# Attention over a graph on one core: the fp32 one-hots of the next chunk move in front of VectorE's wait for the gathered rows

## The chip, the cores and the metric

One core of a Trainium2 chip. The metric is the device time of one execution in microseconds; lower is better.

## The reference

The inputs are 12500 nodes with 256 features (`x`), 200000 edges (`src`, `dst`, sorted by `dst`), edge attributes that the result does not use, and weights of two graph attention layers with 4 heads of 64 channels.

```python
def _gat_layer(h_in, W, a_s, a_d, b, src, dst, n):
    h = (h_in @ W).reshape(n, Hh, Cc)
    alpha_s = jnp.sum(h * a_s, axis=-1)
    alpha_d = jnp.sum(h * a_d, axis=-1)
    e = jax.nn.leaky_relu(alpha_s[src] + alpha_d[dst], 0.2)
    m = jax.lax.stop_gradient(jax.ops.segment_max(e, dst, num_segments=n))
    ex = jnp.exp(e - m[dst])
    alpha = ex / jax.ops.segment_sum(ex, dst, num_segments=n)[dst]
    out = jax.ops.segment_sum(h[src] * alpha[:, :, None], dst, num_segments=n)
    return out.reshape(n, Hh * Cc) + b
```

Every node also gets an edge to itself. The whole is `x + gelu(layer1(gelu(layer0(relu(layernorm(x))))))`.

## The kernel before

A first stage normalizes the nodes and writes, for each node, a row of 264 fp32 numbers (per head 64 channels and two logits) into a table in HBM. Then each of the two layers runs over the edges in **chunks** of 14 x 128 = 1792 edges, 112 chunks in a layer. One chunk is one step. Layer 0 writes the table that layer 1 gathers from; layer 1 writes the output.

What happens to a chunk, in the order of its work:

- SP loads its edge data (`edge`, L353), its destinations broadcast to all partitions (`dst_b`, L358), marks of runs (`mark`, L362), in the second layer rows of x for the residual (`x_row`, L368), and the nodes' own rows (`self_row`, L376).
- GpSimd gathers the rows of the chunk's source nodes with 14 indirect DMAs of 128 rows each (L502) into one of four buffers `G`. It waits for the matmuls of the chunk that used the buffer four chunks ago and for the edge data, and for nothing else.
- VectorE takes the logits out of the rows (`take_values`, L835, which waits for the landing of all 14), finds a running maximum per destination by scans over the free axis (`scan_runs`, L843 and L845) and, with two transposes of TensorE in between (L1089, L1090), over the partitions (`scan_partitions`, L865 to L872, ends in `carry`). TensorE turns the carry back (`carries_back`, L1096 and L1097). `logits_of_edges` (L916, L921) and `falls` (L925 to L941) make the exponents; `falls` waits for the transposes of the carry. ScalarE takes the exponentials (L599).
- In the next step VectorE multiplies the rows by their weights in three parts (`weigh`, L829: 4, 3 and 3 of the 14 slots), ScalarE the last 4 slots (L572). TensorE sums the weighted rows per node with 14 matmuls (`sum_up`, L1107): the stationary operand is an fp32 one-hot of each slot, 128 edges by 128 nodes, which VectorE makes with one comparison of 1792 elements per partition (`one_hots_of_edges`, L851; two buffers, by the chunk's parity). The comparison reads `iota_f` and `dloc`, both in SBUF. It waits for `dloc` of its chunk (made at L794) and for the sums of the chunk two earlier, which read the same buffer.
- In the step after that, the node's shares and means (`node_shares`, `node_means`), Gelu, and in layer 0 the next table's rows; in layer 1 the residual (`residual`, L967) a step later still, and the stores.

Each engine runs one hand-written order through a software pipeline of four stages. A step's body gets four chunks: `after` (the newest, whose rows are landing), `now` (being weighed and summed), `before` (shares and means) and `earlier` (output). On VectorE the body is `dve_body` (L969). In it, `one_hots_of_nodes` and `logit_parts` of `after` come first, then the first weighing of `now`, the residual of `earlier`, then `take_values` with its wait, the other two weighings with the scans between them, and the rest. TensorE's body (`pe_body`, L1137) has the sums of `now` in four parts, with `ends_to_rows` behind the first part, the next table's rows behind the second (layer 0 alone), and `carries_back` behind the third. SP issues `x_row` for a later chunk once the residual has freed its buffer (L366).

Of the kernel before, what the change touches and what calls it, by code (L numbers as in the profile page):

```python
# [17 lines left out]
def wide(ap, axis, n):  # L18

    shape = list(ap.shape)  # L20
    return ap.unsqueeze(axis).broadcast_to(shape[:axis] + [n] + shape[axis:])


def two_layer_graph_attention(nc, x, src, dst, edge_attr, W0, a_src0, a_dst0, b0, W1, a_src1, a_dst1, b1, out):
# [35 lines left out]
    with ExitStack() as ctx:  # L60
# [587 lines left out]
        def _(dve):  # L648
# [141 lines left out]
            def one_hots_of_nodes(t):  # L790

                dve.wait_ge(s["edge_landed"][t.u], t.landed(16))
                dve.wait_ge(s["onehot_ready"], t.done(1))
                nc.vector.tensor_scalar(dloc[:], edge[t.u][:, E_DST, :], steps[:, F_BASE, bass.ds(t.k, 1)], None, ALU.subtract  # L794
                                        ).then_inc(s["dloc_ready"], 1)
                dve.wait_ge(s["onehotT_ready"], t.done(1))
                nc.vector.tensor_scalar(node[:], node_f[:], steps[:, F_BASE, bass.ds(t.k, 1)], None, ALU.add).then_inc(s["node_ready"], 1)
                dve.wait_ge(s["run_ready"], t.done(1))
                nc.vector.tensor_copy(turn[:, 0:H * PITCH].rearrange("p (h t) -> p h t", t=PITCH)[:, :, 1:SLOTS],
                                      wide(edge[t.u][:, E_TURN, 1:SLOTS], 1, H)).then_inc(s["turn_ready"], 1)  # L800
                dve.wait_ge(s["carry_ready"], t.done(1))
                nc.vector.tensor_copy(runs[:, 0:1], runs[:, P:P + 1]).then_inc(s["prior_ready"], 1)
                dve.wait_ge(s["dst_landed"][t.half], (t.i * 2 + t.u // 2) * 16 + 16)
                dve.wait_ge(s["node_ready"], t.done(0))
                dve.wait_ge(s["ad_done"], t.done(2))
                nc.vector.tensor_scalar(onehotT[t.half][:].rearrange("d t e -> d (t e)"), dst_b[t.half][:], node[:, 0:1], None, ALU.is_equal  # L806
                                        ).then_inc(s["onehotT_ready"], 1)

            def logit_parts(t):

                of = logits_of(t.u)
                dve.wait_ge(s["self_landed"][t.u], t.landed(16))
                dve.wait_ge(s["ad_done"], t.done(1))
                nc.vector.tensor_copy(logit_p[:, 0], of).then_inc(s["part0_ready"], 1)
                dve.wait_ge(s["part0_ready"], t.done(0))
                nc.vector.tensor_tensor(logit_r[:], of, logit_p[:, 0], ALU.subtract).then_inc(s["rest_ready"], 1)
                dve.wait_ge(s["rest_ready"], t.done(0))
                nc.vector.tensor_copy(logit_p[:, 1], logit_r[:]).then_inc(s["part1_ready"], 1)
                dve.wait_ge(s["part1_ready"], t.done(0))
                nc.vector.tensor_tensor(logit_p[:, 2], logit_r[:], logit_p[:, 1], ALU.subtract).then_inc(s["parts_ready"], 1)  # L820

            def weigh(t, part):
                t0, t1 = PARTS[part]
                if part == 0:
                    dve.wait_ge(s["w_ready"], t.done(0))
                    nc.vector.tensor_tensor(G4[t.u][:, :, :, C + 1].rearrange("p t h -> p h t"), G4[t.u][:, :, :, C].rearrange("p t h -> p h t"),
                                            value[:, 1, :, 0:SLOTS], ALU.mult).then_inc(s["wmax_ready"], 1)
                rows = G[t.u][:, t0:t1, :].rearrange("p t (h c) -> p (t h) c", h=H)
                nc.vector.tensor_tensor(rows[:, :, 0:C], rows[:, :, 0:C], rows[:, :, C:C + 1].broadcast_to([P, (t1 - t0) * H, C]), ALU.mult  # L829
                                        ).then_inc(s["weighted"][part], 1)  # L830

            def take_values(t):
                dve.wait_ge(s["landed"][t.u], t.landed(16 * SLOTS))
                dve.wait_ge(s["pre_ready"], t.done(1))
                nc.vector.tensor_copy(value[:, 0, :, 0:SLOTS], G4[t.u][:, :, :, C].rearrange("p t h -> p h t")).then_inc(s["value_ready"], 1)  # L835

            def scan_runs(t):
                flat = value[:, 0].rearrange("p h t -> p (h t)")
                size = H * PITCH
                dve.wait_ge(s["value_ready"], t.done(0))  # L840
                dve.wait_ge(s["turn_ready"], t.done(0))
                dve.wait_ge(s["rowT_done"], t.done(1))
                nc.vector.tensor_tensor_scan(ahead[:].rearrange("p h t -> p (h t)"), turn[:, 0:size], flat, 0.0, ALU.add, ALU.max  # L843
                                             ).then_inc(s["ahead_ready"], 1)
                nc.vector.tensor_tensor_scan(behind[:].rearrange("p h t -> p (h t)")[:, ::-1], turn[:, 1:size + 1][:, ::-1], flat[:, ::-1],  # L845
                                             0.0, ALU.add, ALU.max).then_inc(s["behind_ready"], 1)

            def one_hots_of_edges(t):
                dve.wait_ge(s["dloc_ready"], t.done(0))
                dve.wait_ge(s["sum_done"], t.done(2))  # L850
                nc.vector.tensor_tensor(onehot[t.half][:], wide(iota_f[:], 1, SLOTS), wide(dloc[:], 2, P), ALU.is_equal  # L851
                                        ).then_inc(s["onehot_ready"], 1)

            def run_maxima(t):
                dve.wait_ge(s["ahead_ready"], t.done(0))
                dve.wait_ge(s["behind_ready"], t.done(0))
                dve.wait_ge(s["known_ready"], t.done(1))
                nc.vector.tensor_tensor(run_max[:], ahead[:], behind[:], ALU.max).then_inc(s["run_ready"], 1)
# [55 lines left out]
            def logits_of_edges(t):  # L914
                dve.wait_ge(s["ad_done"], t.done(0))
                nc.vector.tensor_reduce(of_node[:].rearrange("p k h t -> p (k h) t"),  # L916
                                        bank[0][:, 0:SLOTS * 6 * H].rearrange("p (t q a) -> p a t q", q=3, a=2 * H),
                                        AX.X, ALU.add).then_inc(s["of_node_ready"], 1)
                dve.wait_ge(s["of_node_ready"], t.done(0))
                dve.wait_ge(s["run_ready"], t.done(0))  # L920
                nc.vector.tensor_tensor(known[:], run_max[:, :, 0:SLOTS], of_node[:, 0], ALU.max).then_inc(s["known_ready"], 1)  # L921
# [40 lines left out]
            def residual(t):  # L962
                if t.L == 1:
                    dve.wait_ge(s["x2_landed"][t.u], t.r * 16 + (t.at // NB) * 16 + 16)
                    dve.wait_ge(s["act_ready"], t.done(0))
                    dve.wait_ge(stored, t.k * 16 + 16)
                    nc.vector.tensor_tensor(y_out[:], act_o[t.half][:], x_row[t.u][:], ALU.add).then_inc(s["y_ready"], 1)  # L967

            def dve_body(earlier, before, now, after):  # L969
                if after:  # L970
                    one_hots_of_nodes(after)
                    logit_parts(after)
                if now:
                    weigh(now, 0)
                if earlier:
                    residual(earlier)
                if after:
                    take_values(after)
                if now:
                    weigh(now, 1)  # L980
                if after:
                    scan_runs(after)
                if now:
                    weigh(now, 2)
                if after:
                    one_hots_of_edges(after)
                    run_maxima(after)
                    scan_partitions(after)
                if before:
                    node_shares(before)  # L990
                if after:
                    logits_of_edges(after)
                    falls(after)
                if before:
                    node_means(before)

            pipeline(nc.vector, dve_body)
            dve.wait_ge(tail_landed, 32)
            nc.vector.tensor_tensor(tail_y[:], tail_a[:], tail_x[:], ALU.add).then_inc(tail_ready, 1)  # L999
# [185 lines left out]
```

## Time and profile before

| what | value |
| --- | --- |
| median of 3 runs | 4526.45 us (4523.82 to 4527.35) |
| profiled execution, its own time | 4532.11 us |
| its span | 4530.1 us |
| GpSimd busy | 3339.6 us, 74% of the span |
| VectorE busy | 3265.9 us, 72% |
| TensorE matmul busy | 2872.7 us, 63% |
| ScalarE busy | 2220.9 us, 49% |
| DMA | 660.18 MB, 146 GB/s mean |

The times of a timeline are microseconds from the start of the span. An engine's idle time stands in brackets behind the instruction that followed it, with what ended it; "issue" means that the engine waited for nothing that the profile shows. The first chunk of the first layer is gathered from 210.9 us on, the first of the second layer from 2349.4 us on, and the last gather of all is issued at 4487.9 us. A line number is that of the listing above. In a line, POOL is GpSimd, DVE VectorE, PE TensorE, ACT ScalarE and SP SyncE.

### The profile page before, as it was taken

The numbers are of one execution on the slowest core, as the hardware profiler recorded it, in microseconds if no ns is written. First come the engines' busy times: TensorE is split into PE (matmuls) and PEld (weight loads), VectorE is DVE, ScalarE is ACT, GpSimd is POOL, SyncE is SP. The second block draws the span as 40 slices with busy tenths as digits, with TensorE's granted clock in tenths as the row PEclk, the third lists the DMA queues.
The fourth block names the chain that finished last, engine by engine and source line by source line (L and its number), as shares of the span: only waits on it lengthen the run. The fifth ranks groups of instructions, "written<-read, shape, count | busy, mean of one in ns | idle before, by whom it ended". The sixth has DMA issues, their size and how long they took to land. (4 is left out here: it accounts for less than half of the span.)

```text
span 4530.1 us, 66823 instructions
## 1 busy us (share of the span) xinstructions
PE 2872.7 (63%) x12054; PEld 2017.1 (45%) x12054; DVE 3265.9 (72%) x12161; ACT 2220.9 (49%) x6943; POOL 3339.6 (74%) x3209
## 2 busy tenths in 40 slices
PE   4756666666666666666646666656665666666665
PEld 3534444444444444444434444434444444444443
DVE  5567777777777777777756777777777777777776
ACT  2535555555555555555543444444444444444444
POOL 3277777777777777777757777777777777777774
PEclk9967777777787777777767777777777777777777
DMA  4545555555555555555535555555555555555553
GB/s 142 182 132 141 146 142 143 142 142 142 142 143 141 142 142 142 142 142 142 142 105 144 154 154 154 152 153 151 153 152 154 152 153 153 153 154 154 154 152 104
DMA packets 333406, 660.18 MB, mean 146 GB/s; under 512 B 100251, under 2 KB 199663, under 8 KB 333261
## 3 DMA queue, kind: packets, MB, share of 16 engines
q0 software_dynamic: 154224, 437.69, 37.1%
q1 hardware_dynamic: 128952, 172.16, 12.0%
q10 hardware_dynamic: 50198, 50.01, 3.3%
q14 instruction: 24, 0.20, 0.0%
q8 instruction: 8, 0.13, 0.0%
HBM read 596.92 MB, written 62.65 MB: 146 GB/s over the span
## 5 line engine op out<-in xcount | busy, mean ns | idle before, releaser
L502 POOL DMA_INDIRECT rows_all<-table,edge x3136 | 3283.1, 1047 | 998.1 <-issue 998.1
L1107 PE MATMUL bank<-rows_all,onehot 128*128 128x264 f32 x6272 | 2183.5, 508 | 121.5 <-DVE rows_all L829 117.9
L1107 PEld LDWEIGHTS bank<-rows_all,onehot 128*128 128x128 f32 x6272 | 1529.3, 254 | 507.5 <-issue 168.5
L572 ACT ACTIVATE rows_all<-rows_all 128x64 f32<-128x64 f32 x3584 | 876.5, 333 | 0.1
L585 ACT ACTIVATE share<-node_d 128x8 f32<-128x8 f32 x224 | 46.7, 208 | 1655.6 <-DVE node_d L912 1655.6
L835 DVE COPY value<-rows_all 128x56 f32<-128x56 f32 x224 | 49.4, 221 | 978.8 <-DMA rows_all<-table,edge 978.8
L829 DVE TENSOR_TENSOR rows_all<-rows_all 128x768 f32<-128x768 f32 (+1 forms) x672 | 694.2, 1033 | 0.0
L1080 PE MATMUL bank<-logit_p,onehotT 128*128 128x24 bf16 x3136 | 118.3, 180 | 576.1 <-DVE onehotT L806 407.3
L851 DVE TENSOR_TENSOR onehot<-iota_f,dloc 128x1792 f32<-128x1792 f32 x224 | 458.0, 2044 | 0.0
L608 ACT ACT_TABLE_LOAD x224 | 287.4, 1283 | 339.4 <-issue 199.0
L1080 PEld LDWEIGHTS bank<-logit_p,onehotT 128*128 128x128 bf16 x3136 | 101.0, 103 | 672.3 <-DVE onehotT L806 483.6
L1089 PE MATMUL bank<-ident,ahead 128*4 128x128 f32 x224 | 69.0, 308 | 506.7 <-DVE ahead L843 506.7
L1117 PE MATMUL bank<-total,heir 128*128 128x264 f32 x448 | 164.4, 451 | 315.2 <-DVE heir L947 257.3
L1089 PEld LDWEIGHTS bank<-ident,ahead 128*4 128x4 f32 x224 | 18.4, 82 | 644.5 <-DVE ahead L843 644.5
L585 ACT ACT_TABLE_LOAD x222 | 284.8, 1283 | 4.0
L1117 PEld LDWEIGHTS bank<-total,heir 128*128 128x128 f32 x448 | 69.9, 196 | 400.3 <-DVE total L946 400.1
L594 ACT ACTIVATE own_part<-self_row,share 128x64 f32<-128x64 f32 x896 | 239.2, 357 | 0.0
L590 ACT ACTIVATE old_part<-bank,share 128x65 f32<-128x65 f32 x896 | 208.2, 316 | 9.6
L958 DVE SCALAR_TENSOR_TENSOR mean_o<-summed,inv,bias 128x64 f32<-128x64 f32 x896 | 195.6, 281 | 7.9
L1133 PE MATMUL bank<-w_ext,act_oT 128*128 128x264 f32 x448 | 160.3, 493 | 0.9 <-ACT act_oT L580 0.9
L806 DVE TENSOR_SCALAR onehotT<-dst_b,node 128x1792 bf16<-128x1792 int16 x224 | 151.1, 675 | 0.1
L1133 PEld LDWEIGHTS bank<-w_ext,act_oT 128*128 128x128 f32 x448 | 118.1, 264 | 33.3 <-ACT act_oT L580 1.6
(167 smaller groups left out, 3326.3 us busy)
## 6 DMA issues: line engine op xcount, KB each, us to landing
dst_b<-dst_row SPq DMA_DIRECT2D x224, 448.0 KB, 4.4
rows_all<-table,edge POOLq DMA_INDIRECT x3136
self_row<-table SPq DMA_DIRECT2D x224, 132.0 KB, 2.4
table<-row ACTq DMA_DIRECT2D x112, 132.0 KB
x_row<-in_x_dram SPq DMA_DIRECT2D x112, 128.0 KB, 2.8
out_dram<-y_out ACTq DMA_DIRECT2D x112, 128.0 KB
act_pad<-act_o ACTq DMA_DIRECT2D x112, 128.0 KB
table<-row POOLq DMA_DIRECT2D x24, 528.0 KB, 3.4
```

The lines of the kernel that those rows point to most:

```text
L502: nc.gpsimd.indirect_dma_start(out=G[u][:, j, :], out_offset=None, in_=table[L][0:N, :], in_offset=bass.IndirectOffsetOnAxis(ap=index[:, j ...
L572: last = nc.scalar.activation(G4[t.u][:, j, h, 0:C], G4[t.u][:, j, h, 0:C], ACT.Copy, scale=G4[t.u][:, j, h, C:C + 1])
L585: nc.scalar.activation(share[:], node_d[:], ACT.Exp).then_inc(s["share_ready"], 1)
L590: last = nc.scalar.activation(old_part[:, h, :], bank[5][:, h * HW:h * HW + C + 1], ACT.Copy, scale=share[:, 1, h:h + 1])
L594: last = nc.scalar.activation(own_part[:, h, :], self_row[t.u][:, h * HW:h * HW + C], ACT.Copy, scale=share[:, 0, h:h + 1])
L608: nc.scalar.activation(act_o[t.half][:], mean_o[:], ACT.Gelu).then_inc(s["act_ready"], 1)
L829: nc.vector.tensor_tensor(rows[:, :, 0:C], rows[:, :, 0:C], rows[:, :, C:C + 1].broadcast_to([P, (t1 - t0) * H, C]), ALU.mult).then_inc(s[ ...
L851: nc.vector.tensor_tensor(onehot[t.half][:], wide(iota_f[:], 1, SLOTS), wide(dloc[:], 2, P), ALU.is_equal).then_inc(s["onehot_ready"], 1)
L1080: last = nc.tensor.matmul(bank[0][:, j * w:(j + 1) * w], onehotT[t.half][:, j, :], logit_p[:].rearrange("d q k h -> d (q k h)"), start=Tru ...
L1107: last = nc.tensor.matmul(bank[3 + t.half][:, 0:ROW], onehot[t.half][:, j, :], G[t.u][:, j, :], start=(j == 0), stop=(j == SLOTS - 1))
L1117: nc.tensor.matmul(bank[5][:, 0:ROW], heir[:], total[:].rearrange("p h c -> p (h c)"), start=True, stop=True).then_inc(s["old_done"], 1)
L1133: last = nc.tensor.matmul(bank[7][:, 0:ROW], act_oT[:, j, :], w_ext[:, 1, j, :], start=(j == 0), stop=(j == KC - 1))
```

## The change

`one_hots_of_edges(after)` is called ahead of `take_values(after)`, behind the first weighing of `now` and the residual of `earlier`; it stood behind the third weighing. Nothing else is touched: the same instruction with the same two waits, at another place in VectorE's order.

```diff
--- before.py
+++ after.py
@@ -975,6 +975,7 @@
                 if earlier:
                     residual(earlier)
                 if after:
+                    one_hots_of_edges(after)
                     take_values(after)
                 if now:
                     weigh(now, 1)
@@ -983,7 +984,6 @@
                 if now:
                     weigh(now, 2)
                 if after:
-                    one_hots_of_edges(after)
                     run_maxima(after)
                     scan_partitions(after)
                 if before:
```

## Rows read from the trace of the kernel before

**Rows 1.** The page, costliest groups: busy us, mean ns of one, idle time before, releaser.

```profile
L502 POOL DMA_INDIRECT rows_all<-table,edge x3136 | 3283.1, 1047 | 998.1 <-issue 998.1
...
L851 DVE TENSOR_TENSOR onehot<-iota_f,dloc 128x1792 f32<-128x1792 f32 x224 | 458.0, 2044 | 0.0
```

**Rows 2.** Windows of the two layers, the gathers of L502 alone: length, GpSimd busy.

```profile
205.00:2309.00 2104.00, 1620.57 (x1568) 0.77 0.51 142
2350.00:4500.00 2150.00, 1661.41 (x1568) 0.73 0.55 152
```

**Rows 3.** Timeline, a second-layer step from take_values: start us, us.

```profile
3305.00 0.21 DVE L835 COPY value<-rows_all 128x56 f32<-128x56 f32 x1 [4.21 <-DMA rows_all<-table,edge]
3305.12 0.95 DVE L829 TENSOR_TENSOR rows_all<-rows_all 128x768 f32<-128x768 f32 x1
3305.33 1.56 POOL L502 DMA_INDIRECT rows_all<-table,edge  x1 [0.30 <-issue]
3305.99 0.28 DVE L843 TENSOR_TENSOR_SCAN ahead<-turn,value 128x60 f32<-128x60 f32 x1
...
3307.20 0.95 POOL L502 DMA_INDIRECT rows_all<-table,edge  x1 [0.31 <-issue]
3307.21 2.04 DVE L851 TENSOR_TENSOR onehot<-iota_f,dloc 128x1792 f32<-128x1792 f32 x1
3308.45 1.63 POOL L502 DMA_INDIRECT rows_all<-table,edge  x1 [0.30 <-issue]
...
3310.17 0.41 DVE L872 TENSOR_TENSOR carry<-runs,mark 4x256 f32<-4x256 f32 x1
```

**Rows 4.** Line L502, whole run: shortest, median and longest gather in ns.

```profile
L502 POOL DMA_INDIRECT rows_all<-table,edge x3136: 942/946/2716, 210.9 to 4487.9; - x196
```

**Rows 5.** The same timeline, head of the next step up to its take_values.

```profile
3318.16 1.22 DVE L829 TENSOR_TENSOR rows_all<-rows_all 128x1024 f32<-128x1024 f32 x1
...
3319.22 0.98 POOL L502 DMA_INDIRECT rows_all<-table,edge  x1 [0.31 <-issue]
3319.30 0.42 DVE L967 TENSOR_TENSOR y_out<-act_o,x_row 128x256 f32<-128x256 f32 x1
...
3319.95 0.34 SPq L368 DMA_DIRECT2D x_row<-in_x_dram  x1
3320.50 0.95 POOL L502 DMA_INDIRECT rows_all<-table,edge  x1 [0.30 <-issue]
...
3324.01 0.21 DVE L835 COPY value<-rows_all 128x56 f32<-128x56 f32 x1 [4.30 <-DMA rows_all<-table,edge]
```

**Rows 6.** Timeline, a first-layer step from take_values to the next.

```profile
1373.81 0.21 DVE L835 COPY value<-rows_all 128x56 f32<-128x56 f32 x1 [3.96 <-DMA rows_all<-table,edge]
...
1380.84 0.20 PE L1097 MATMUL bank<-ident,carry 4*128 4x4 f32 x1
...
1381.71 0.26 DVE L925 TENSOR_TENSOR reach<-edge,bank 128x112 f32<-128x112 f32 x1
...
1387.16 1.22 DVE L829 TENSOR_TENSOR rows_all<-rows_all 128x1024 f32<-128x1024 f32 x1
...
1389.49 0.95 POOL L502 DMA_INDIRECT rows_all<-table,edge  x1 [0.30 <-issue]
...
1392.22 0.21 DVE L835 COPY value<-rows_all 128x56 f32<-128x56 f32 x1 [3.85 <-DMA rows_all<-table,edge]
```

**Rows 7.** Timeline of the second-layer step again: transposes of the carry, last matmuls, falls.

```profile
3311.30 0.20 PE L1097 MATMUL bank<-ident,carry 4*128 4x4 f32 x1
...
3311.43 2.05 PE L1107 MATMUL bank<-rows_all,onehot 128*128 128x264 f32 x8
...
3312.89 0.27 DVE L925 TENSOR_TENSOR reach<-edge,bank 128x112 f32<-128x112 f32 x1
```

**Rows 8.** Waits, TensorE: us in total, times, longest us.

```profile
PE bank L1096 <- DVE carry L872: 40.7, 66, 2.7
```

## The prediction

> **What bounds the kernel now.** I looked first at the costliest groups, for the engine that never rests. GpSimd's gathers (POOL, L502) have 3283.1 us of work and 998.1 us of idle time "before" them, all of it put down to issue, never to another engine [rows 1]. So GpSimd is not waiting for a buffer or an index: each step (one chunk) it issues 14 gathers, and their pace is the step's pace. Next, the windows of the two layers: 1568 gathers take 1620.57 us in the first and 1661.41 us in the second [rows 2]. With some 0.305 us of idle time before each (in brackets in the timeline [rows 3]), a step costs (1620.57 + 1568 x 0.305) / 112 = 18.74 us and 19.10 us. Third, one gather's own duration: median 946 ns, longest 2716 [rows 4]. Fourteen undisturbed ones would take 14 x (0.946 + 0.305) = 17.51 us, so 1.2 and 1.6 us of each step are gathers made longer.
>
> The timeline of a step of the second layer shows by what. I count all times from take_values at 3305.00, and number the gathers of one chunk 0 to 13. The gather of 3305.33 takes 1.56 and ends 0.82 after the weighing that it met (3306.07). The next begins at 3307.20, 0.01 before the one-hots, and takes 0.95. The third begins at 3308.45 inside the one-hots, takes 1.63 and ends 0.83 after them (3309.25) [rows 3]. Each time the rule is: **a gather that begins inside a long VectorE operation over two SBUF operands is held until that ends, then needs 0.82 us; one that begins 0.13 us (0.946 - 0.82) or less before the end, or just before the start, is not held.** At the first of the three the scan of 3305.99 starts as the weighing ends, and yet the gather ends 0.82 after the weighing: it gets in between two back-to-back operations [rows 3].
>
> VectorE idles 4.21 us before take_values, for the rows' landing, which is set by the last gather [rows 3]. Gather 13 ends at 3320.50 + 0.95 = +16.45, and take_values follows 2.56 later at 3324.01, a step of 19.01 [rows 5]. In the first layer it ends at +16.63 and the landing takes 1.78 [rows 6].
>
> **The change part by part.** (1) The work moved: 224 x 2.044 us [rows 1]. It leaves the stretch behind the second and third weighing and stands in front of the wait. It issues no DMA. As the wait comes from GpSimd, VectorE's idle time is kept in sum and only lies elsewhere: **worth 0 in a step**. The cover is the 4.21 us, 2.04 of which it fills directly.
>
> (2) The waits moved: its wait for the matmuls of two chunks earlier now stands ahead of take_values, which is queued behind it. Those matmuls end at 3311.43 + 2.05 = 3313.48, +8.5 [rows 7], and the one-hots come at +12.7 or later: 0, with 4 us in hand. dloc is made earlier still.
>
> (3) Everything behind moves up by 1.96 (2.04 less the 0.08 by which neighbours overlap, 3306.07 against 3305.99 [rows 3]). The carry goes from +5.17 to +3.21. But falls needs TensorE's transposes, which end at 3311.30 + 0.20 = +6.50, against falls at +7.89 now [rows 7]. It can come up to +6.55, not +5.93: the whole tail of the step moves by 1.34 alone. That TensorE, not the carry, is late there is usual: only 66 of 224 transposes wait for the carry [rows 8]. I take 7 steps in 10 as late, 3 as not.
>
> (4) What GpSimd then meets, second layer, TensorE late. Gather 2 still ends with the weighing, at +1.89; 3 runs free from +2.20; 4 begins at +3.45 and meets the carry (to +3.62): ends +4.44. From there 1.25 apart: 5 at +4.75 up to 11 at +12.25. The first weighing now lies at 13.16 - 1.34 = +11.82 to +13.04 [rows 5], holds 11 to +13.86; residual and one-hots follow, to +15.34; 12 begins at +14.17, is held to +16.16; 13 runs from +16.47 to **+17.41, against +16.45 now: +0.96**. Where TensorE is not late, the weighing ends at +12.42, 11 begins 0.17 before that and loses 0.04, the one-hots end at +14.72, 13 at +16.79: +0.34. Mean 0.7 x 0.96 + 0.3 x 0.34 = +0.77.
>
> (5) The landing in the second layer. The residual frees x_row's load, issued at 3319.95, just ahead of gather 13 at 3320.50 [rows 5]; nothing like it stands there in the first layer. The load now goes out some 1.3 to 2 us earlier and leaves the last gather alone, though dst_b's load, which follows it, comes nearer. The bounds are 0 (2.56 stays) and -0.78 (1.78 [rows 6]). I take -0.4, the middle, as one load goes and another comes. Second layer: (0.77 - 0.40) x 112 = **+41 us**.
>
> (6) First layer, no residual. TensorE late: transposes end at 1380.84 + 0.20 = +7.23, falls +7.28 for +7.90, shift 0.62 [rows 6]. The weighing lies at +12.73 to +13.95. Gather 8 loses 0.04 to a small operation, 12 begins at +13.50 and is held to +14.77, 13 begins at +15.08 inside the one-hots (to +15.91) and ends at +16.73, against +16.63: +0.10. Not late: 11 is held to +13.43, 12 to +15.39, 13 ends at +16.64: +0.01. Mean +0.07 x 112 = **+8 us**.
>
> (7) At each layer's end no gather follows; there the path from the last take_values loses at most 2.04: **-4 us** for both, and nothing if TensorE is late.
>
> Sum: 41 + 8 - 4 = +45 us. The profiled execution (4532.1 with its span of 4530.1) lies 5.7 above the median, so 4577 for such an execution and **4571 us** against 4526.45.
>
> **The rivals.** *Faster: the weighing slips past gather 11.* Place: the second layer's step head. If falls comes up by the full 1.96 in every step, the weighing ends at or before +12.38, and gather 11 runs free. Price: +0.34 there, and if the landing also drops by 0.6: (0.34 - 0.60) x 112 + 1 - 4 = -32, 4494 us. It decides at +12.38: 0.04 before the weighing's end of the early case. For it: 66 steps have TensorE early [rows 8]. Against: the others, and TensorE's matmuls of parts 1 and 2 are not made shorter or earlier by anything in the change.
>
> *No change.* The same operations hold the same gathers, merely at other places; with the landing at its lower bound the sum is (0.77 - 0.78) x 112 + 8 - 4 = +3, 4529 us. It also follows if one-hots hold no gather at all. The Trainium skill (SBUF — State Buffer, "Who interferes with whom") infers just that: a tensor_tensor takes only the read interface, and descriptor generation needs the write interface. By that rule the two one-hot terms would vanish and this rival would stand. The trace disagrees: 1.63 us against 0.95 on either side of the one-hots' start [rows 3].
>
> *Much slower.* If weighing, residual and one-hots hold a gather as one block, 11 ends at +16.16, 12 at +17.41, 13 at +18.66: 1.25 more in each step, 4571 + 280 = 4851 us. The scan at 3305.99, behind which the gather does not wait, speaks against it [rows 3].
>
> *VectorE was the bound.* Then 224 x 2.04 = 457 us would go, 4069 us. GpSimd's rows exclude it nearly [rows 1].
>
> **How the numbers follow.** Forecast 0.60, faster by slipping 0.16, no change 0.17, much slower 0.05, VectorE 0.02. 0.2% (9 us) is about what a measurement of this kernel can tell from no change. Faster 0.16 + 0.02 = 0.18, same 0.17, slower 0.60 + 0.05 = 0.65. The forecast's own range is 4540 to 4640: with the landing unchanged the sum is 86 + 8 - 4 = +90, 4616, and small operations at new places can add 0.1 a step in each layer, 24 us. Downwards the range takes in no change and most of the faster case, to 4505. Left out are much slower, VectorE, and the ends of the rest, 0.2 together: 4505 to 4640.
>
> **What would show it.** The 14 gathers of a second-layer step should take longer (1661.41 in the window goes to some 1740), of a first-layer step about the same. The one-hots should stand before take_values, with gather 12 of 1.6 to 2.0 us inside them; gather 4, now 1.63, should fall to about 1.0. Falls should show idle time released by TensorE, for the first time in most steps. The idle time before take_values should stay near 4 us or fall by what (3) says, and x_row's load lie some 6 us before take_values. It is wrong if the gathers' sum falls, or if GpSimd shows a wait other than issue.

## The result, and the profile after

The change makes the kernel slower: 4573.88 us (median of 6) against 4523.3 us, a ratio of 1.0107 with a 95% interval of 1.0094 to 1.012. The medians differ by 50.6 us, the two profiled executions, from which the rows are read, by 44.8. The forecast was 4571, inside 4505 to 4640, for the same reason at large; three of its terms missed and nearly cancel (below). In what follows, the numbers in parentheses behind a time are its ratio to the kernel before and the 95% interval of that ratio. One execution of experiment 7's kernel took 4511.05 us, in a slower state than its other three (4256 to 4264), and is left out of its time.

The page of the kernel after, its costliest groups:

```profile
L502 POOL DMA_INDIRECT rows_all<-table,edge x3136 | 3330.8, 1062 | 996.0 <-issue 993.0
...
L835 DVE COPY value<-rows_all 128x56 f32<-128x56 f32 x224 | 47.6, 213 | 783.1 <-DMA rows_all<-table,edge 783.1
...
L851 DVE TENSOR_TENSOR onehot<-iota_f,dloc 128x1792 f32<-128x1792 f32 x224 | 451.8, 2017 | 0.0
...
L925 DVE TENSOR_TENSOR reach<-edge,bank 128x112 f32<-128x112 f32 x224 | 60.6, 271 | 241.2 <-PE bank L1097 239.8
```

GpSimd's gathers grew from 3283.1 to 3330.8 us [rows 1], +47.7; the span grew from 4530.1 to 4575.1, +45.0. The idle time before the gathers is still "issue" in all but 3 us. So the whole loss is gathers that take longer. VectorE's work is nearly the same (3265.9 us before, 3272.5 after). Its wait in front of take_values shrank from 978.8 us to 783.1, and that in front of falls (L925) grew from 8.6 to 241.2: the idle time moved, and the sum of the two grew by 36.9 us, as VectorE has the same work in a longer span. The two lines in the kernel before:

```profile
L835 DVE COPY value<-rows_all 128x56 f32<-128x56 f32 x224 | 49.4, 221 | 978.8 <-DMA rows_all<-table,edge 978.8
...
L925 DVE TENSOR_TENSOR reach<-edge,bank 128x112 f32<-128x112 f32 x224 | 59.3, 265 | 8.6 <-PE bank L1097 8.6
```

The two layers, the gathers of L502 alone, first in the kernel before (with windows a little wider than in [rows 2], which cut a gather at two edges), then after; the third number is GpSimd's time:

```profile
205.00:2333.00 2128.00, 1621.11 (x1568) 0.77 0.51 141
2345.00:4540.00 2195.00, 1662.01 (x1568) 0.73 0.54 149
```

```profile
205.00:2333.00 2128.00, 1644.34 (x1568) 0.74 0.51 141
2345.00:4540.00 2195.00, 1686.47 (x1568) 0.71 0.53 149
```

+23.2 us in the first layer and +24.5 us in the second, 0.21 and 0.22 us a step. The two layers lose alike.

The waits after:

```profile
POOL rows_all L502 <- issue: 993.0, 3126, 37.6
...
DVE reach L925 <- PE bank L1097: 239.8, 180, 2.8
...
PE bank L1096 <- DVE carry L872: 3.1, 2, 1.5
```

The longest gap before a gather, between the layers, is 37.6 us (39.9 before). From the last gather's end to the end of the span the traces give 41.3 us before and 40.6 after. Together -3.0 us at the layers' ends: 47.7 - 3.0 = 44.7, which is the span's growth (45.0) to within 0.3. Only 2 transposes of the carry still wait for the carry, which were 66 [rows 8], and falls waits for TensorE in 180 of 224 steps.

The timeline of a second-layer step after:

```profile
3376.35 0.33 SPq L358 DMA_DIRECT2D dst_b<-dst_row  x1
...
3377.46 0.21 DVE L835 COPY value<-rows_all 128x56 f32<-128x56 f32 x1 [2.70 <-DMA rows_all<-table,edge]
3377.58 0.95 DVE L829 TENSOR_TENSOR rows_all<-rows_all 128x768 f32<-128x768 f32 x1
3378.39 0.96 POOL L502 DMA_INDIRECT rows_all<-table,edge  x1 [0.30 <-issue]
...
3380.70 0.41 DVE L872 TENSOR_TENSOR carry<-runs,mark 4x256 f32<-4x256 f32 x1
3380.91 1.03 POOL L502 DMA_INDIRECT rows_all<-table,edge  x1 [0.30 <-issue]
...
3389.07 1.21 DVE L829 TENSOR_TENSOR rows_all<-rows_all 128x1024 f32<-128x1024 f32 x1
...
3390.04 1.07 POOL L502 DMA_INDIRECT rows_all<-table,edge  x1 [0.30 <-issue]
3390.20 0.41 DVE L967 TENSOR_TENSOR y_out<-act_o,x_row 128x256 f32<-128x256 f32 x1
...
3390.54 2.01 DVE L851 TENSOR_TENSOR onehot<-iota_f,dloc 128x1792 f32<-128x1792 f32 x1
3390.85 0.34 SPq L368 DMA_DIRECT2D x_row<-in_x_dram  x1
3391.41 1.96 POOL L502 DMA_INDIRECT rows_all<-table,edge  x1 [0.30 <-issue]
...
3393.68 0.95 POOL L502 DMA_INDIRECT rows_all<-table,edge  x1 [0.30 <-issue]
...
3393.99 0.33 SPq L358 DMA_DIRECT2D dst_b<-dst_row  x1
...
3398.84 0.21 DVE L835 COPY value<-rows_all 128x56 f32<-128x56 f32 x1 [6.29 <-DMA rows_all<-table,edge]
```

Gather 2 (3378.39) begins 0.14 us before the end of the second weighing, the one right behind take_values, and takes 0.96: hardly held. The first weighing (to 3390.28) holds the gather of 3390.04, which ends at 3391.11, 0.83 behind it. The next begins at 3391.41 in the one-hots (to 3392.55) and ends at 3393.37, 0.82 behind them: 1.96 us, where one inside them took 1.63 before [rows 3]. x_row's load is out at 3390.85, long before the last gather (3393.68), but dst_b's load follows at 3393.99, beside that gather; take_values comes 4.21 us behind the gather's end. In the step before, dst_b went out at 3376.35, after its last gather, and that landing took 1.88.

To compare the kernels I put each gather over 0.97 us down to the VectorE operation whose end lies 0.82 us before the gather's, in 103 steps of the first layer and 102 of the second, and divide by the steps. This is what each kind of operation held, in us a step, for the first layer and the second; the other kernels are those of the experiments, whose numbers stand behind their names:

| kernel | one-hots | weighings | all operations |
| --- | --- | --- | --- |
| before | 0.73, 0.68 | 0.39, 0.86 | 1.24, 1.63 |
| after | 0.69, 1.02 | 0.48, 0.53 | 1.45, 1.83 |
| after_iota_psum (1) | 0, 0 | 0.30, 0.91 | 0.46, 1.10 |
| before_iota_psum (2) | 0, 0 | 0.80, 1.38 | 0.93, 1.51 |
| after_residual_behind (3) | 0.69, 0.69 | 0.42, 0.96 | 1.36, 1.88 |
| after_carries_early (4) | 0.69, 1.02 | 0.49, 0.49 | 1.38, 1.65 |
| after_split (5) | 0.08, 0.10 | 0.39, 0.64 | 0.64, 0.98 |
| before_split (6) | 0.07, 0.07 | 0.45, 0.62 | 0.74, 0.97 |
| after_weights_psum (7) | 0, 0 | 0, 0 | 0.23, 0.25 |
| before_weights_psum (8) | 0, 0 | 0, 0 | 0.20, 0.31 |
| after_doubled (9) | 1.48, 1.83 | 0.50, 0.80 | 2.16, 2.85 |

### The profile page after: what moved, and what is told of

Its sections match the earlier page's. It is cut to its first block and busy times, and to the rows that moved or that the text cites. A ratio compares the mean times of both kernels' runs of the same rounds, so it can differ in the third digit from the quotient of the medians.

```text
span 4575.1 us, 66823 instructions
## 1 busy us (share of the span) xinstructions
PE 2930.7 (64%) x12054; PEld 2061.9 (45%) x12054; DVE 3272.5 (72%) x12161; ACT 2222.2 (49%) x6943; POOL 3387.5 (74%) x3209
## 5 line engine op out<-in xcount | busy, mean ns | idle before, releaser
L502 POOL DMA_INDIRECT rows_all<-table,edge x3136 | 3330.8, 1062 | 996.0 <-issue 993.0
L1107 PE MATMUL bank<-rows_all,onehot 128*128 128x264 f32 x6272 | 2242.6, 519 | 131.4 <-DVE rows_all L829 129.1
L1107 PEld LDWEIGHTS bank<-rows_all,onehot 128*128 128x128 f32 x6272 | 1577.9, 262 | 532.7 <-issue 172.9
L835 DVE COPY value<-rows_all 128x56 f32<-128x56 f32 x224 | 47.6, 213 | 783.1 <-DMA rows_all<-table,edge 783.1
L1089 PE MATMUL bank<-ident,ahead 128*4 128x128 f32 x224 | 79.4, 354 | 749.9 <-DVE ahead L843 749.6
L599 ACT ACTIVATE rows_all<-fall 128x56 f32<-128x56 f32 x224 | 67.8, 303 | 367.3 <-DVE fall L941 364.8
L925 DVE TENSOR_TENSOR reach<-edge,bank 128x112 f32<-128x112 f32 x224 | 60.6, 271 | 241.2 <-PE bank L1097 239.8
L1117 PE MATMUL bank<-total,heir 128*128 128x264 f32 x448 | 152.9, 423 | 85.2 <-DVE total L946 57.2
L806 DVE TENSOR_SCALAR onehotT<-dst_b,node 128x1792 bf16<-128x1792 int16 x224 | 153.6, 686 | 0.2
```

Source lines behind the costliest of these rows:

```text
L502: nc.gpsimd.indirect_dma_start(out=G[u][:, j, :], out_offset=None, in_=table[L][0:N, :], in_offset=bass.IndirectOffsetOnAxis(ap=index[:, j ...
L1107: last = nc.tensor.matmul(bank[3 + t.half][:, 0:ROW], onehot[t.half][:, j, :], G[t.u][:, j, :], start=(j == 0), stop=(j == SLOTS - 1))
```

## The experiments

The theory: GpSimd's 14 gathers set a step's length; a VectorE operation over two SBUF operands holds a gather that begins inside it until its end; moving the one-hots changes which gathers are held and how long. Rivals: the time is in falls' new wait for TensorE, in later landings, or in VectorE's own work.

**1 and 2. The one-hots with one operand in PSUM**, the memory that TensorE writes its results to and VectorE reads as well, in the kernel after and in the kernel before. The row of indices is copied once to the PSUM bank that held the transposed carries (`bank[2]`); these move to `bank[1]`, where `falls` now reads them. The edit, shortened:

```diff
+            iota_p = bank[2][:, 0:P]
+            dve.wait_ge(hnT_copied[1], GROUPS // 2 * GROUP + 2)
+            link(nc.vector.tensor_copy(iota_p, iota_f[:]))
...
-   nc.vector.tensor_tensor(onehot[t.half][:], wide(iota_f[:], 1, SLOTS), wide(dloc[:], 2, P), ALU.is_equal
+   nc.vector.tensor_tensor(onehot[t.half][:], wide(iota_p, 1, SLOTS), wide(dloc[:], 2, P), ALU.is_equal
...
-   nc.tensor.transpose(bank[2][:, 0:H], carry[:, 0, :], ident[0:H, 0:H])
+   nc.tensor.transpose(bank[1][:, 2 * P:2 * P + H], carry[:, 0, :], ident[0:H, 0:H])
```

Expected of the first:

> The kernel after the change, but the one-hots read the row of indices from PSUM instead of SBUF, so that this operation has one SBUF operand alone (the two transposed carries move into the first bank to make room). Theory (GpSimd's gathers are the bound, and a VectorE operation over two SBUF operands holds a gather that begins inside it): in the trace after, the one-hots hold gathers for 0.685 us of a first-layer step and 1.02 us of a second-layer step; both go, (0.685 + 1.02) x 112 = 191 us: about 4380 us, 4330 to 4430 since the other operations meet the gathers at other places; no gather's end lies 0.82 us behind the one-hots' end. Rival 1 (the time of the change came from falls waiting for TensorE, or from later landings of the rows): nothing of that is touched, 4560 to 4590. Rival 2 (VectorE's time counts): 4574 or slower, as the operation itself is not shorter.

Expected of the second:

> The same edit on the kernel before the change. Theory: the one-hots hold 0.727 us of a first-layer step and 0.68 us of a second-layer step there; (0.727 + 0.68) x 112 = 158 us go, about 4365 us, 4320 to 4420. With the holding gone, the place of the one-hots should matter little: within 40 us of the other kernel of this pair. Rival 1 (the place costs through falls and landings): this one stays some 50 us ahead of the pair's other kernel, at 4523 if the holding is no cost at all.

Measured: 4383.9 us on the kernel after (0.9697, 0.9681 to 0.9713), 4477.61 on the kernel before (0.9899, 0.9883 to 0.9916). A step's timeline of the first, in its own line numbers (L832 is the weighing, L854 the one-hots):

```profile
3314.19 1.22 DVE L832 TENSOR_TENSOR rows_all<-rows_all 128x1024 f32<-128x1024 f32 x1
...
3314.54 1.68 POOL L502 DMA_INDIRECT rows_all<-table,edge  x1 [0.30 <-issue]
...
3315.65 2.02 DVE L854 TENSOR_TENSOR onehot<-bank,dloc 128x1792 f32<-128x1792 f32 x1
...
3316.53 0.95 POOL L502 DMA_INDIRECT rows_all<-table,edge  x1 [0.30 <-issue]
```

The gather of 3316.53 begins 0.88 us into the one-hots, which run to 3317.67, and takes 0.95: not held. Of the 223 gathers of this run that begin inside the one-hots, more than 0.13 us before their end, none takes over 0.949 us. The weighing, still with both operands in SBUF, holds the gather of 3314.54 (1.68). The theory's number for the kernel after (about 4380) holds, and both rivals, which left it at 4560 or more, fall. For the kernel before it missed by 112 us: the one-hots' own holding went to 0 there too, but the weighings took 0.80 and 1.38 us a step where they took 0.39 and 0.86, as every operation then met the gathers at other places. Nor did the pair come within 40 us of each other, as expected: the kernel with the one-hots in their old place is 94 us slower. So what an operation holds can be read and taken away; what the others hold afterwards can't be had by subtraction.

**3. The residual behind the one-hots.**

```diff
-                if earlier:
-                    residual(earlier)
                 if after:
                     one_hots_of_edges(after)
+                if earlier:
+                    residual(earlier)
+                if after:
                     take_values(after)
```

> The kernel after, with the residual behind the one-hots instead of in front of them. Theory: in the second layer the one-hots then follow the first weighing directly, as in the first layer, and a gather that the weighing released comes 0.33 us later in them, so they hold 0.70 us instead of 1.02: (1.02 - 0.70) x 112 = 36 us, about 4538 us, 4515 to 4560, the first layer as it was. Rival (the length of the stretch counts, not its order): 4574 within 10 us.

Measured: 4570.36 us (1.0104, 1.0087 to 1.0121), against the kernel after's 1.0107: no gain. The one-hots' holding in the second layer fell from 1.02 to 0.69 us, just as expected, but the weighings' rose from 0.53 to 0.96. The time lies outside the theory's range and within the rival's, so it does not decide between them. The trace does: the first weighing and the one-hots together held 0.36 + 1.02 = 1.38 us in the kernel after and 0.38 + 0.69 = 1.07 here, so the order counts; what rose is the weighing behind take_values, from 0.16 to 0.58. Again the local term was right and the rest moved.

**4. The carry's transposes ahead of the third sums.**

```diff
+                if after:
+                    carries_back(after)
                 if now:
                     sum_up(now, 2)
-                if after:
-                    carries_back(after)
-                if now:
                     sum_up(now, 3)
```

> The kernel after, with TensorE's transposes of the carry ahead of the third part of the sums instead of behind it. The wait of falls for TensorE (239.8 us in all in the trace after) should mostly go. Theory: it lies beside GpSimd's gathers and costs nothing by itself; its end only shifts where VectorE's long operations meet the gathers: 4574 within 45 us to either side, and the wait in front of take_values grows by what falls no longer waits. Rival 1 (falls' wait is what the change cost): about 4525 us or less, with GpSimd's gathers as long as now.

Measured: 4545.8 us (1.0053, 1.0036 to 1.0069). Falls' idle time went from 241.2 to 44.0 us and the wait in front of take_values rose from 783.1 to 958.8: of the 197 us of wait removed, 176 reappeared there. The 28 us gained are GpSimd's gathers, which fell from 3330.8 to 3302.4:

```profile
L502 POOL DMA_INDIRECT rows_all<-table,edge x3136 | 3302.4, 1053 | 996.4 <-issue 995.2
...
L835 DVE COPY value<-rows_all 128x56 f32<-128x56 f32 x224 | 48.1, 215 | 958.8 <-DMA rows_all<-table,edge 958.8
```

So falls' wait for TensorE is no cost by itself, but taking it away moves the operations against the gathers, and that gives back 28 of the 50.6 us. The one-hots still hold 0.69 and 1.02 us and the weighings hardly less; what fell is the rest, from 0.28 us a step to 0.20 in the first layer and to 0.14 in the second.

**5 and 6. The one-hots in 14 short operations**, on both kernels:

```diff
-   nc.vector.tensor_tensor(onehot[t.half][:], wide(iota_f[:], 1, SLOTS), wide(dloc[:], 2, P), ALU.is_equal
-                           ).then_inc(s["onehot_ready"], 1)
+   for j in range(SLOTS):
+       last = nc.vector.tensor_scalar(onehot[t.half][:, j, :], iota_f[:], dloc[:, j:j + 1], None, ALU.is_equal)
+   last.then_inc(s["onehot_ready"], 1)
```

> The kernel after, with the one-hots made by 14 short operations (one slot of 128 elements each, compared with one number per partition) in the same place, all operands in SBUF. Theory (a gather is held until the end of the one operation that it met, and gets in behind it): the most that such an operation can hold is its own length less 0.13 us, a tenth of a us or nothing; the 0.685 and 1.02 us a step go as with the indices in PSUM: about 4384 us, 4330 to 4440. VectorE's work may grow by up to 1 us a step, which lies in the wait in front of take_values. Rival (what counts is how long VectorE is busy on SBUF in all, not the length of one operation): 4560 or more.

> The same 14 short operations in the kernel before the change. Theory: like before_iota_psum (4478 us), 4420 to 4520: the one-hots' own holding goes, and the weighings meet the gathers anew. Rival: 4523 or more.

Measured: 4389.23 us (0.9715, 0.9699 to 0.9731) and 4398.43 us (0.9735, 0.9719 to 0.9752). The first as expected; the second 22 us below its range, as the weighings there held 0.45 and 0.62 us where experiment 2 had 0.80 and 1.38. The page of the first:

```profile
L502 POOL DMA_INDIRECT rows_all<-table,edge x3136 | 3145.9, 1003 | 996.4 <-issue 993.0
...
L852 DVE TENSOR_SCALAR onehot<-iota_f,dloc 128x128 f32<-128x128 f32 x3136 | 642.5, 296 | 0.0
...
L835 DVE COPY value<-rows_all 128x56 f32<-128x56 f32 x224 | 53.7, 240 | 311.1 <-DMA rows_all<-table,edge 310.0
```

VectorE's work grew from 3272.5 to 3464.2 us and its wait fell to 311.1, and yet the kernel is faster by 185 us. The edit changes the form of the operation as well as its length, but the short form holds too: of the 452 gathers that begin inside the 14 comparisons, 235 take longer, none over 1.11 us. What counts is the length of the one operation that a gather meets, not the sum.

**7 and 8. The weights in PSUM as well**, on experiments 1 and 2. ScalarE writes the exponentials twice:

```diff
+   act.wait_ge(s["weighted"][DVE_PARTS - 1], t.done(1))
+   nc.scalar.activation(bank[2][:, P:P + SLOTS * H].rearrange("p (t h) -> p h t", h=H), fall[:], ACT.Exp)
    nc.scalar.activation(G4[t.u][:, :, :, C].rearrange("p t h -> p h t"), fall[:], ACT.Exp).then_inc(s["w_ready"], 1)
...
-   rows[:, :, C:C + 1].broadcast_to([P, (t1 - t0) * H, C]), ALU.mult
+   bank[2][:, P + t0 * H:P + t1 * H].unsqueeze(2).broadcast_to([P, (t1 - t0) * H, C]), ALU.mult
```

> after_iota_psum, and ScalarE writes the exponentials a second time, to PSUM, from where VectorE's three weighings read them: the weighings too then have one SBUF operand alone. Theory: in the trace of after_iota_psum the weighings still hold 0.295 us of a first-layer step and 0.911 us of a second-layer step; both go, (0.295 + 0.911) x 112 = 135 us: 4384 - 135 = 4249 us, 4215 to 4300. Undisturbed gathers alone would take 14 x 1.251 = 17.51 us a step. Rival (another bound comes next: the landing, TensorE, ScalarE with its longer work): above 4330.

> The same on before_iota_psum. Theory: its weighings hold 0.796 and 1.377 us a step, (0.796 + 1.377) x 112 = 243 us go: 4478 - 243 = 4235 us, 4200 to 4300, and within 40 us of after_weights_psum: once no long operation holds a gather, the place of the one-hots is worth no more than what the layers' ends gain, about 4 us for the kernel with the change. Rival (the place itself costs): the pair is 50 us apart as the two kernels were.

Measured: 4261.44 us (0.9431, 0.9412 to 0.945) and 4268.25 us (0.9451, 0.9435 to 0.9467). The gathers and the wait in front of take_values of the first, then the gathers of the second:

```profile
L502 POOL DMA_INDIRECT rows_all<-table,edge x3136 | 3016.4, 962 | 996.3 <-issue 986.2
...
L840 DVE COPY value<-rows_all 128x56 f32<-128x56 f32 x224 | 59.4, 265 | 517.5 <-DMA rows_all<-table,edge 517.5
```

```profile
L502 POOL DMA_INDIRECT rows_all<-table,edge x3136 | 3019.8, 963 | 997.5 <-issue 997.2
```

Both numbers hold, and a gather takes 962 and 963 ns in the mean, near the 946 of an undisturbed one. With nothing long left to hold a gather, the place of the one-hots is worth 7 us in favour of the change, 3.4 of them gathers and the rest at the layers' ends: the place as such costs nothing. These two beat both kernels.

**9. The one-hots twice**, in the kernel after, so that what holds the gathers is doubled.

```diff
+   nc.vector.tensor_tensor(onehot[t.half][:], wide(iota_f[:], 1, SLOTS), wide(dloc[:], 2, P), ALU.is_equal
+                           ).then_inc(s["once_ready"], 1)
+   dve.wait_ge(s["once_ready"], t.done(0))
    nc.vector.tensor_tensor(onehot[t.half][:], wide(iota_f[:], 1, SLOTS), wide(dloc[:], 2, P), ALU.is_equal
                            ).then_inc(s["onehot_ready"], 1)
```

> The kernel after, with the one-hots made twice, one behind the other, in the same place. Theory: the second operation, some 2.05 us long, begins about 0.1 us behind the first; a gather that the first one held ends 0.82 us behind it and the next one begins 0.3 us later, inside the second, and is held until its end: 2.15 - 0.13 - 1.125 = 0.9 us more in each step, 0.9 x 224 = 200 us: about 4775 us, 4700 to 4850. Rival 1 (VectorE's time counts): 2.1 x 224 = 470 us more, 5044. Rival 2 (only the first gather of a stretch is held): 4574 within 45.

Measured: 4783.19 us (1.0588, 1.057 to 1.0605).

```profile
L502 POOL DMA_INDIRECT rows_all<-table,edge x3136 | 3526.6, 1125 | 996.5 <-issue 995.6
...
L835 DVE COPY value<-rows_all 128x56 f32<-128x56 f32 x224 | 49.3, 220 | 382.6 <-DMA rows_all<-table,edge 382.5
```

The gathers grew by 195.8 us, the second operation alone holds 0.80 and 0.81 us a step (expected 0.9), and VectorE still waits 382.6 us in front of take_values. Rival 1 (5044) and rival 2 (4574) both fall.

**10. More of VectorE's work without a second SBUF operand**, on experiment 7: 7 of the 14 slots of the one-hots made once more, from PSUM, in the same way as in 9.

> after_weights_psum, with the first 7 slots of the one-hots made once more ahead of all 14 (both with the indices in PSUM): about 1.1 us more work for VectorE in a step, and none of it with two SBUF operands. Theory: it lies in the wait in front of take_values, 2.0 and 2.3 us a step there: 4262 within 25 us. Rival (VectorE's time counts): 1.1 x 224 = 246 us more, 4508.

Measured: 4255.95 us (0.942, 0.9404 to 0.9435), no slower than experiment 7.

```profile
L502 POOL DMA_INDIRECT rows_all<-table,edge x3136 | 3008.7, 959 | 996.8 <-issue 985.5
...
L840 DVE COPY value<-rows_all 128x56 f32<-128x56 f32 x224 | 57.3, 256 | 220.6 <-DMA rows_all<-table,edge 219.7
```

VectorE's work grew by 246 us, from 3264.2 to 3509.9, and the wait fell by 297, from 517.5 to 220.6: it took it all up. VectorE's time is free here as long as it holds nobody.

## Why the prediction was right in its number, and where its steps failed

*The bound and the rule* held: gathers 0.82 us behind the operation's end, let in between two back-to-back operations, in before, after, and the experiments.

*(1) and (2)*, the work moved and its wait, cost nothing by themselves: the idle time before the one-hots is 0.0 in the page after.

*(3)*, falls late by TensorE in most steps, came as told: 180 of 224 steps, more than the 7 in 10 taken.

*(4) was mis-sized.* The one-hots' own part of the second layer was right: 0.68 to 1.02 us a step, for 1.04 in the walk. But the walk gave +0.77 a step in all, 86 us, and the trace has +0.22. It let gather 2 keep its loss behind take_values in every step and added another in the first weighing where TensorE is late. The first weighing's part did rise, from 0.20 to 0.36, but that of the weighing behind take_values fell from 0.66 in every step to 0.16, with a gather held in 47 of 103 steps (all but the layer's first four and last five): some 56 us that the walk kept. The operations that it passed over went the other way, by +0.19. The steps are not alike after the change: x_row's load, foretold some 6 us ahead of take_values, lies 6 to 8.4 us ahead in 46 of them, about 4.4 in 35 and 1.7 to 2.9 in 22. The walk followed a single step.

*(5), the landing, failed in its sign.* I took 0.4 us off; the median went from 2.53 to 2.68. In most steps the residual's load did get out of the way, but dst_b's, named as the one that comes nearer, took its place in many: in the trace after, in the second-layer steps where dst_b goes out 0.5 to 1.9 us before the last gather's end, the landing takes 2.7 to 4.5 us, and where it goes out 0.6 to 1.3 us behind it, 1.8 to 2.0. That is a regularity within the trace; no run moved this load alone. The step also put the landing into the sum as if it added to the step's length. It doesn't where GpSimd never waits: the step is the sum of its gathers, and the landing only shifts VectorE against them. So the term should have been 0, and the landing belongs into (4), because it sets whether gather 2 meets the weighing behind take_values. Before, the landing took 2.1 to 2.66 us in all 103 of these second-layer steps, and that weighing held 0.66 us in each. After, 15 steps have such a landing and lose 0.65 us; the 35 with 1.8 to 2.1 us lose 0.02, as gather 2 begins when the weighing is almost over, and the 29 with 2.66 to 3.15 lose nothing, as it begins before the weighing; the other 24, with longer landings, lose 0.24. This too is read from the traces; no run changed the landing alone.

*(6) was mis-sized too*: +8 us for the first layer, measured +23.2. The operations that the walk passed over, above all dst_b's one-hots (L806, 0.01 to 0.10 us a step) and summed (L951, 0 to 0.04), met gathers, +0.16 together, and the weighings rose from 0.39 to 0.48. The range had kept 0.1 a step for such operations.

*(7)* was right: -3.0 us for -4.

So 41 + 8 - 4 was in truth 24.5 + 23.2 - 3.0: the second layer's term was too large, the first's too small by nearly as much, and the second's was itself the sum of two errors that go against each other: (4) gave 86 us for 24.5, and (5) took off 45 for nothing. That 4571 came so near 4574 is luck; the sign and the size, some tens of us, are what the reasoning gave. The rival by which one-hots hold nothing is excluded by experiments 1, 5 and 9; the "much slower" rival, holding in one block, by the gathers that get in between; VectorE as the bound by experiment 10. The faster rival wanted falls early in every step, and falls waits for TensorE in 180 of 224; no change (4529) lies below all six times measured (4564 to 4578).

What stays open: why the weighings meet the gathers just so in each variant, and what sets the landing of a step. Experiments 2, 3 and 6 were off mainly for that reason, by 112, 32 and 80 us, so a number for them needs the interplay of many steps. Nor does a run hold TensorE's clock fixed: the mean granted clock was 0.756 of full speed in the profiled execution before and 0.737 after, and a matmul of the sums took 508 and 519 ns. As GpSimd's waits other than issue come to 3 us, TensorE's pace can reach the time only through where the operations lie, and at the layers' ends.

## What to carry to other kernels

Where GpSimd's indirect DMAs set the pace, look at each long VectorE operation for two SBUF operands before asking how long VectorE works: an operand of the one-hots in PSUM, or the same work in short pieces, took the changed kernel to 3% below the kernel before, and an operand of the weighings in PSUM as well to 6% below it, while moving such an operation into a wait that looked free cost 1%. A wait for a landing is not free room if the engine that fetches is held up by what is put there. Of a move, only the moved operation's own holding can be foretold from a step; the others' must be measured.

## What the hardware showed that I had not expected

An operation with one SBUF and one PSUM operand held none: in the traces before and after, 133 gathers begin at least 0.065 us behind the start of L925 (edge data and a PSUM bank, 265 ns) and 0.15 us before its end, and 20 inside L946; none of the 153 takes over 0.955 us, while all 222 that begin inside the one-hots before, and all 223 after, are held. The Trainium skill (SBUF — State Buffer, "Who interferes with whom") says that an operation with two SBUF inputs contends with a GpSimd instruction that reads SBUF and one with at most one, outside the 2-port modes, does not: the traces agree for the one-hots and weighings, with both operands in SBUF or one in PSUM. Its inference that descriptor generation is spared by a tensor_tensor is not borne out: 1.6 to 2.0 us for a gather that takes 0.95.

The comparison of 16-bit integers with one number per partition (L806, 0.67 us, one SBUF operand) holds gathers too: of those that begin at least 0.065 us behind its start and 0.15 us before its end, 6 of 6 before and 51 of 51 after; over both layers it is the largest holder left in experiments 7 and 8. So do the 14 short comparisons of experiment 5 (296 ns each), though only for 0.08 and 0.10 us a step in all. One tensor in SBUF is thus no safe sign; no run shows in which mode these two forms ran.
